# A delta-rule stage: q, k, v and decays laid out by chunk and head, rows by transposition, three weight buffers

### What is the reference?

```python
x = x + attn_a(layernorm(x)); x = x + ffn(layernorm(x))
x = x + attn_b(layernorm(x)); x = x + ffn(layernorm(x))

def attn_b(x):                                   # the delta stage
    q = causal_conv_silu(x @ Wq, ...)            # 4 taps in time, then silu; k and v alike
    g = -jnp.exp(A_log) * softplus(x @ Wfa @ Wfb + dt_bias)
    beta = sigmoid(x @ Wb)
    q = l2norm(q) * SCALE; k = l2norm(k)
    def step(S, inp):                            # S: 128 x 128 for each head
        qt, kt, vt, gt, bt = inp
        S = S * jnp.exp(gt)[..., None]
        vd = (vt - jnp.einsum('bhkv,bhk->bhv', S, kt)) * bt[..., None]
        S = S + kt[..., None] * vd[:, :, None, :]
        return S, jnp.einsum('bhkv,bhk->bhv', S, qt)
    o = scan(step, 0, (q, k, v, g, beta))
    o = o * rsqrt(mean(o * o) + EPS) * o_norm_w * sigmoid(x @ Wga @ Wgb)
    return o @ Wo
```

### What does the change do?

The conv results of q, k and v go to buffers by head (`cbuf`), and the silu writes them into other buffers ordered by chunk, head and token (`done`). Decays and their products with q and k are ordered in that way too, so that the four heads of a chunk are 128 adjacent columns. krow and vrow are four transpositions of 128 by 128 each, 32 in a unit. In `level_early`, two multiplications of VectorE become one of twice the size. One short job moves from "end" to "inner" in the slots 1, 4, 5, 12 and 13. There are three buffers for projection weights in place of four, four buffers for q, k and v in place of three, and one for `junk` in place of two.

```diff
-RING = 4
+RING = 3
-             (1, "inner"): [("vrow", k, 2, every)], (1, "end"): [("vrow", k, 3, every)],
+             (1, "inner"): [("vrow", k, 2, every), ("vrow", k, 3, every)],
-             (4, "inner"): [("turn", p, 0, every)], (4, "end"): [("turn", p, 1, every)],
-             (5, "inner"): [("turn", p, 2, every)], (5, "end"): [("turn", p, 3, every)],
+             (4, "inner"): [("turn", p, 0, every), ("turn", p, 1, every)],
+             (5, "inner"): [("turn", p, 2, every), ("turn", p, 3, every)],
-             (12, "inner"): [("krow", w, 0, every)], (12, "end"): [("dec", w2, 2, every)],
-             (13, "inner"): [("krow", w, 1, every)], (13, "end"): [("dec", w2, 3, every)],
+             (12, "inner"): [("krow", w, 0, every), ("dec", w2, 2, every)],
+             (13, "inner"): [("krow", w, 1, every), ("dec", w2, 3, every)],
...
-        qkv = sb("qkv", [P, 3, HJ, TT])
-        dec = sb("dec", [P, HJ, TT])
-        kq2 = sb("kq", [P, 2, 2, HJ, TT])
+        qkv = sb("qkv", [P, 4, HJ * TT])
+        dec = sb("dec", [P, NG, HJ, C])
+        kq2 = sb("kq", [P, 2, 2, NG, HJ, C])
...
-        junk = sb("junk", [P, 2, P])
+        junk = sb("junk", [P, P])
...
+        def cbuf(u, a):
+            n = 2 * (u % 2) if a == QQ else 2 * ((u + 1) % 2) + (a == VV)
+            return qkv[:, n].rearrange("p (j t) -> p j t", j=HJ)
+        def done(u, a):
+            n = 2 * (u % 2) + (a != KK)
+            return qkv[:, n].rearrange("p (g j t) -> p g j t", g=NG, j=HJ)
...
                 def silu(u, a, signal):
                     act.wait_ge(s["edged"], 3 * u + (2, 1, 3)[a])
-                    act.activation(qkv[:, a], qkv[:, a], ACT.Silu).then_inc(signal, 1)
+                    if a == QQ and u > 0:
+                        act.wait_ge(s["v_silu"], u)
+                    elif a == KK:
+                        act.wait_ge(s["q_silu"], u + 1)
+                    elif a == VV:
+                        act.wait_ge(s["decayed"], 2 * u + 2)
+                        wait_full(act, "level", u, 0)
+                        act.wait_ge(s["q_square"], u + 1)
+                    act.activation(by_head(done(u, a)), in_chunks(cbuf(u, a)), ACT.Silu).then_inc(signal, 1)
...
-                        act.activation(dec[:, n, :], ps[:, bank, :], ACT.Identity,
+                        act.activation(dec[:, :, n, :], ps[:, bank, :].rearrange("p (g t) -> p g t", t=C), ACT.Identity,
...
-                    for a in range(2):
-                        late = kq(u)[:, a, :, TT // 2 * side:TT // 2 * side + TT // 2].rearrange(
-                            "p j (n r m) -> p j n r m", r=2, m=m)[:, :, :, 1, :]
-                        o.done(dve.tensor_tensor(late, late, dv[:, :, :, 0, 0:1].broadcast_to([P, HJ, nb, m]), ALU.mult))
+                    o.done(dve.tensor_tensor(late, late, dv[:, :, 0, 0:1].unsqueeze(1).broadcast_to([P, 2, nb, m]), ALU.mult))
...
                 def by_rows(bank, src, g0):
                     for m in range(4):
-                        for j in range(HJ):
-                            last = pe.matmul(ps[part(j), bank, P * m:P * m + P], chunk(src, g0 + m)[:, j, :], ident,
-                                             start=True, stop=True)
+                        last = pe.transpose(ps[:, bank, P * m:P * m + P], src[:, g0 + m].rearrange("p j t -> p (j t)"), ident)
                     return last
```

More of the change, by code:

```diff
@@ L917, in delta_stage @@
         kb1 = kb1[:, 0:NG]
-        chunk = lambda ap, g: ap[:, :, C * g:C * g + C]
+        def cbuf(u, a):
[4 more added lines that the diff above has]
+            return qkv[:, n].rearrange("p (g j t) -> p g j t", g=NG, j=HJ)
+        by_head = lambda ap: ap.rearrange("p g j t -> p j g t")
+        in_chunks = lambda ap: ap.rearrange("p j (g t) -> p j g t", t=C)
         flat = lambda ap: ap.rearrange("p j t -> p (j t)")
+        flat4 = lambda ap: ap.rearrange("p g j t -> p (g j t)")
         part = lambda j: slice(C * j, C * j + C)
@@ L1069, in take_o @@
                     act.activation(val(u)[:, g, :], ps[:, OPS, mid], ACT.Copy).then_inc(s["o_read"], 1)
-                    if n >= 2:
-                        act.wait_ge(s["o_squared"], n - 1)
+                    if n >= 1:
+                        act.wait_ge(s["o_squared"], n)
                     act.wait_ge(s["o_read"], n + 1)
-                    act.activation(junk[:, n % 2, :], val(u)[:, g, :], ACT.Square,
+                    act.activation(junk[:, :], val(u)[:, g, :], ACT.Square,
                                    accum_out=oss(u)[:, g:g + 1]).then_inc(s["o_squared"], 1)
@@ L1085, in tap @@
                         if a == QQ:
-                            act.wait_ge(s["decayed"], 2 * u)
-                            wait_full(act, "level", u - 1, 0)
-                            act.wait_ge(s["q_square"], u)
+                            act.wait_ge(s["k_silu"], u)
                         elif a == KK:
@@ L1092, in tap @@
                             wait_full(act, "vrow", u - 1, 3)
-                    act.activation(qkv[:, a, j, :], ps[:, bank, :], ACT.Identity,
+                    act.activation(cbuf(u, a)[:, j, :], ps[:, bank, :], ACT.Identity,
                                    bias=par[:, h, 12 + a:13 + a], scale=par[:, h, 4 * a + 3:4 * a + 4])
@@ L1169, in _ @@
                                 act.wait_ge(s["kps"], SLOTS * (w - 1))
-                            act.activation(flat(kq(w)[:, 0]), flat(sg[:]), ACT.Ln, bias=one).then_inc(s["softplus_ln"], 1)
+                            act.activation(flat4(kq(w)[:, 0]), flat(sg[:]), ACT.Ln, bias=one).then_inc(s["softplus_ln"], 1)
                         if sl == 1 and post:
@@ L1184, in _ @@
                                 h = HJ * (w % HG) + j
-                                last = act.activation(dec[:, j, :], dec[:, j, :], ACT.Exp, scale=nega[:, h:h + 1])
+                                last = act.activation(dec[:, :, j, :], dec[:, :, j, :], ACT.Exp, scale=nega[:, h:h + 1])
                             last.then_inc(s["decay_ready"], 1)
@@ L1192, in _ @@
                                 wait_full(act, "turn", p, 3)
-                            act.activation(by_tokens(val(w)), qkv[:, QQ], ACT.Square).then_inc(s["q_square"], 1)
+                            act.activation(in_chunks(by_tokens(val(w))), by_head(done(w, QQ)), ACT.Square).then_inc(s["q_square"], 1)
                         if sl == 13 and prep:
@@ L1200, in _ @@
                                 wait_full(act, "rows", p, 3)
-                            act.activation(flat(sg[:]), flat(dec[:]), ACT.Abs).then_inc(s["softplus_abs"], 1)
+                            act.activation(flat(sg[:]), flat4(dec[:]), ACT.Abs).then_inc(s["softplus_abs"], 1)
                         if sl == 15 and ahead:
@@ L1208, in _ @@
                             act.wait_ge(s["k_silu"], w + 1)
-                            act.activation(by_tokens(kkt(w)), qkv[:, KK], ACT.Square).then_inc(s["k_square"], 1)
+                            act.activation(in_chunks(by_tokens(kkt(w))), by_head(done(w, KK)), ACT.Square).then_inc(s["k_square"], 1)
                         for at in ("long", "inner"):
@@ L1248, in convolve @@
                     h, bank = HJ * (u % HG) + j, bank_of("proj", u, i)
-                    y_ = qkv[:, a, j, :]
+                    y_ = cbuf(u, a)[:, j, :]
                     tap_ = lambda dl: dve.scalar_tensor_tensor(y_[:, dl:TT], ps[:, bank, 0:TT - dl],
@@ L1265, in edges @@
                         wait_read(dve, "proj", u, 4 * (1, 0, 2)[a] + j)
-                    dve.tensor_tensor(qkv[:, a, :, 0:3], qkv[:, a, :, 0:3], bnd(u)[:, a], ALU.add).then_inc(s["edged"], 1)
+                    dve.tensor_tensor(cbuf(u, a)[:, :, 0:3], cbuf(u, a)[:, :, 0:3], bnd(u)[:, a], ALU.add).then_inc(s["edged"], 1)
                 def boundary(u):
@@ L1296, in near_zero @@
                     o.wait(mark[("series", u, 2)])
-                    dve.tensor_scalar(flat(kq(u)[:, 1]), flat(sg[:]), 2.0 ** -8, None, ALU.is_lt).then_inc(s["series_done"], 1)
+                    dve.tensor_scalar(flat4(kq(u)[:, 1]), flat(sg[:]), 2.0 ** -8, None, ALU.is_lt).then_inc(s["series_done"], 1)
                 def choose(u):
-                    ln, mask = flat(kq(u)[:, 0]), flat(kq(u)[:, 1])
+                    ln, mask = flat4(kq(u)[:, 0]), flat4(kq(u)[:, 1])
                     o.wait(mark[("series", u, 2)])
@@ L1309, in softplus @@
                     o.wait(mark[("choose", u)])
-                    dve.scalar_tensor_tensor(flat(dec[:]), flat(dec[:]), 0.0, flat(kq(u)[:, 0]),
+                    dve.scalar_tensor_tensor(flat4(dec[:]), flat4(dec[:]), 0.0, flat4(kq(u)[:, 0]),
                                              ALU.max, ALU.add).then_inc(s["softplus_sum"], 1)
@@ L1315, in decayed @@
                     dve.wait_ge(s["decay_ready"], u + 1)
-                    dve.tensor_tensor(flat(kq(u)[:, a]), flat(qkv[:, a]), flat(dec[:]), ALU.mult).then_inc(s["decayed"], 1)
```

(39 more changed lines are left out.)

### What does the profiler show before the change?

How to read it: one execution, slowest core, us unless ns; L and a number is a source line. 1 busy time by engine, 2 the same in 40 slices (tenths; PEclk the granted TensorE clock), 3 DMA queues, 4 the chain that set the end, 5 groups by cost and what they waited for, 6 DMA issues and landing times. The chain is left out here.

```text
span 3480.7 us, 85705 instructions
## 1 busy us (share of the span) xinstructions
PE 3303.9 (95%) x37008; PEld 1592.0 (46%) x37008; DVE 2164.4 (62%) x3706; ACT 1486.1 (43%) x3401; POOL 125.9 (4%) x457
## 2 busy tenths in 40 slices
PE   7989999986889999999999999999999877999999
PEld 4444444432444454544545454444444433444443
DVE  2354515424888778788877978877897625451441
ACT  2031101104466755766675676566567533110110
POOL 0000000000000000000000000000000000000000
PEclk9999999998989999999999999999999878999999
DMA  3022222114111111121111211101211003322221
GB/s 118 0 63 73 85 79 63 46 61 157 36 29 39 41 54 39 36 72 42 42 54 39 65 36 48 42 27 50 66 42 32 18 25 120 76 73 88 64 55 61
DMA packets 99318, 196.19 MB, mean 56 GB/s; under 512 B 10248, under 2 KB 35464, under 8 KB 96384
## 3 DMA queue, kind: packets, MB, share of 16 engines
q1 hardware_dynamic: 98944, 190.71, 17.5%
HBM read 173.64 MB, written 17.04 MB: 55 GB/s over the span
## 5 line engine op out<-in xcount | busy, mean ns | idle before, releaser
L1608 PE MATMUL psum<-dl_xt,dl_wqkv 128*128 128x512 f32 x1536 | 764.3, 621 | 9.5 <-DVE dl_qkv L1250 9.5
L1250 DVE SCALAR_TENSOR_TENSOR dl_qkv<-psum,dl_par,dl_qkv 128x511 f32<-128x511 f32 (+2 forms) x576 | 428.4, 744 | 32.7 <-ACT dl_tails L1097 25.7
L481 PE MATMUL psum<-xnt_sb,wmats 128*128 128x512 f32 x896 | 408.3, 593 | 2.2 <-DVE f_partial L707 2.2
L1608 PEld LDWEIGHTS psum<-dl_xt,dl_wqkv 128*128 128x128 f32 x1536 | 262.8, 190 | 265.5 <-issue 230.3
L481 PE MATMUL psum<-f_token_sums,wmats 128*128 128x512 f32 x672 | 306.8, 592 | 0.0
L707 DVE TENSOR_TENSOR f_partial<-f_partial,psum 128x512 f32<-128x512 f32 x112 | 77.0, 687 | 310.1 <-PE psum L481 308.8
L481 PEld LDWEIGHTS psum<-xnt_sb,wmats 128*128 128x128 f32 x896 | 169.4, 190 | 217.5 <-issue 211.5
L1615 PE MATMUL psum<-dl_wo,dl_sg 128*128 128x512 f32 x512 | 257.1, 621 | 0.9 <-issue 0.8
L596 ACT ACTIVATE f_partial<-psum 128x512 f32<-128x512 f32 x32 | 19.1, 597 | 550.6 <-PE psum L481 550.6
L1093 ACT ACTIVATE dl_qkv<-psum,dl_par 128x512 f32<-128x512 f32 x192 | 148.9, 776 | 217.6 <-PE psum L1608 217.5
L537 PE MATMUL psum<-f_wdown,f_hidden_a 128*128 128x512 f32 x512 | 224.3, 592 | 0.0
(11 more groups left out here) (217 smaller groups left out, 4833.7 us busy)
## 6 DMA issues: line engine op xcount, KB each, us to landing
dl_wqkv<-in_dw_qkv SPq DMA_DIRECT2D x192, 256.0 KB, 2.6
f_wdown<-in_wdowns SPq DMA_DIRECT2D x64, 512.0 KB, 3.5
wmats<-in_wmats SPq DMA_DIRECT2D x56, 512.0 KB, 3.4
dl_wo<-in_dwo SPq DMA_DIRECT2D x16, 1024.0 KB, 5.3
f_weights_b<-f_weights_by_expert SPq DMA_DIRECT2D x24, 512.0 KB, 8.9
x_sb<-in_x SPq DMA_DIRECT2D x4, 1024.0 KB, 9.1
x_after_experts<-x_sb SPq DMA_DIRECT2D x16, 256.0 KB, 2.5
xn_transposed<-xnt_sb SPq DMA_DIRECT2D x4, 1024.0 KB, 5.8
```

Source lines behind the costliest of these rows:

```text
L481: ins = pe.matmul(ps[:, bank, :], wm[:, m % WRING, block, k, :], moving[:, k, :], start=(fresh and k == 0), stop=(last_of and k == 1), ski ...
L1250: tap_ = lambda dl: dve.scalar_tensor_tensor(y_[:, dl:TT], ps[:, bank, 0:TT - dl], par[:, h, 4 * a + 3 - dl:4 * a + 4 - dl], y_[:, dl:TT], ...
L1608: last = pe.matmul(ps[:, bank, :], wq[:, n % RING, m, :], xt[:, u // HG % 2, m, :], start=(m == 0), stop=(m == KC - 1))
```

### What were the times without the change?

| what | value |
|---|---|
| median of 3 executions | 3482.23 us (3477.02 to 3483.1) |
| the profiled execution | 3482.49 us, span 3480.7 us |
| TensorE (PE) busy | 3303.9 us, 95% |
| VectorE (DVE) busy | 2164.4 us, 62% |
| ScalarE (ACT) busy | 1486.1 us, 43% |
| matmul instructions | 37008 |
| VectorE instructions | 3706 |

### What happened to the run time?

The kernel now needs 1.6% less time.

| | before | after |
|---|---|---|
| median | 3482.66 us (3477.02 to 3483.96, 4 executions) | 3425.3 us (3422.81 to 3427.73, 4 executions) |
| the profiled execution, span | 3482.49 us, 3480.7 us | 3426.05 us, 3424.3 us |
| TensorE busy | 3303.9 us | 3244.6 us |
| matmul instructions | 37008 | 33424 |

The ratio of after to before is 0.9838, with a 95% interval of 0.9821 to 0.9855: 57 us faster. The prediction was 3439 us. (The median before is now that of four executions; that of the first three was 3482.23 us.)

A forecast was written before the change was run, and what follows sets the result against it. The prediction took TensorE to bound the delta stage. From 3482.2 us it took off 53.8 us for shorter krow and vrow jobs and added 11 us of waits for the state, giving 3439 us, range 3420 to 3464.

The forecast's parts named there:

- The bound: Delta stage: TensorE, busy 117.51 of 118 us, sets the time, so work taken from it shortens the span.
- The saving: TensorE's krow and vrow jobs: 1.01 us becomes 0.59 us, 0.42 us each, 8 jobs in 16 units, 53.8 us.
- The place of the return: Head of a unit: VectorE finishes slot 1's state addition late, so TensorE waits about 0.35 us to read it.
- The size of the return: Waits for the state: 0.35 us, as much again where the second job moved ahead; 16 x 0.7 = 11 us.
- The merged multiplication: VectorE's joined multiplications: counted as nothing, since they end no wait of TensorE.
- Ahead of the first chunk: Stretch before the delta stage's first chunk: the prediction gave it no term of its own beyond the row jobs' saving.
- The new layout, ScalarE's permuted writes and the three weight buffers: ScalarE's permuted writes and the weight buffers: counted as nothing, ending no wait of TensorE; the layout had no separate term.
- The other side: ScalarE's permuted writes slow or state additions late in four or five slots: 64 us lost, 3492 us; chance of slower 0.03.

### Why was the prediction right, and which terms were mis-sized?

The main cause is TensorE's 512 transpositions of 128 by 128 in place of 2048 products of a 32-column block with the identity. The change made the kernel 57 us faster (ratio 0.9838). With the products put back alone, on the new layout, the kernel took 3478.4 us, ratio 0.9997 to the kernel before: nothing is left of the gain. The sum of the prediction was 53.8 us saved, 11 us given back, 3439 us; measured were 3425.3 us, 14 us less and near the lower end of the stated range.

- The bound. It was said that TensorE bounds the delta stage, so that its work comes off the span. Right: it lost 59.3 us of busy time and the span lost 56.4 us.
- The saving. It was priced at 0.42 us for each of the 128 jobs that turn k and v from channels to tokens on partitions, from the kernel's other transposing job. Right: a unit of the delta stage is worked in 16 slots, one for each chunk of 32 tokens, and slots 13, 14 and 15, with one such job each, are 0.43, 0.42 and 0.42 us shorter, and slot 0, with two, 0.86 us. The price held because a like instruction of the same shape stood in the trace before. The Trainium skill, in "Perfetto Trace Analysis", section "Transposes", says to use the transpose for a logical transposition and not a normal matmul, and this trace agrees: with the weights and products of the old form a pair of jobs took 1.89 us, and takes 1.02 us.
- The place of the return. It was said that VectorE's list holds the state addition of slot 1, and that TensorE then waits about 0.35 us there. Right: TensorE waits 0.36 us in the trace after, and slot 1 is 0.46 us shorter where its two jobs had 0.89 us to give (7.45 to 6.56 us). With one 2.28 us pass of VectorE left out in that stretch, slot 1 fell to exactly 6.56 us.
- The size of the return: this step failed. A second 0.35 us was allowed for the jobs that moved ahead of the state step. 0.43 us a unit came back in slot 1, and nothing else: the slots 5 and 6 exchange 0.14 us. With the placement put back alone slot 1 is as long (6.99 us), and a unit's slots add up to 116.82 us, as against 116.83 us. So the term was 0.43 x 16 = 7 us and not 11 us.
- The merged multiplication was counted as nothing, "since none ends a wait of TensorE". Wrong in a small way: VectorE's residual holds TensorE's solve for u in slot 12, where TensorE waits 0.69 us after the change and 0.85 us with the multiplication split again. Two merges of 0.07 us each stand in VectorE's list ahead of it. That is worth 0.15 us a unit, 2.4 us in all.
- Ahead of the first chunk, nothing was counted beyond its four row jobs (1.7 us). It starts 4.4 us sooner (928.2 us after 932.7 us). TensorE waits often there (it is busy for 99.4 of the 124 us from 806 us on, which already belong to the delta stage), and no single part of the change carries the 4.4 us: the first chunk starts at 932.7 us with the transpositions alone, at 931.2 us with merge and placement but the old products, and at 929.4 us with either merge or placement put back. These are single traces, and with all three put back it starts at 933.2 us, so the cause stays open.
- The new layout, ScalarE's permuted writes and the three weight buffers were counted as nothing. Right: with only these left, the ratio is 1.0001 (0.9991 to 1.0010).
- The other side, 64 us lost because ScalarE's writes slow down or state additions come late in four or five slots, did not happen. The silu over 2048 columns takes 1.91 us before and after, and only slot 1 has a new wait of over 0.2 us.

The sum came out 14 us too high because its misses point the same way: 4 us of the return, 2.4 us of the merge, 2.7 us ahead of the first chunk, and 1 us of the saving (0.43 in place of 0.42 us a job). The other 4 us are not assigned to a term.

What made the transposition cheaper than the products has two parts that no run here took apart: it turns a block of 128 columns at once and not 32 of them, and it is one instruction, where a float32 product is two. An estimate from rows of these traces: a projection's instruction over 512 columns takes 1.91 / 4 = 0.48 us from start to start, which, if the cost goes with the columns, is 0.12 us for 128 of them and 0.24 us for the two instructions of a product over a full block. The four products with 32 weight columns cost as much, 1.89 / 8 = 0.24 us a block, and a transposition costs 1.02 / 8 = 0.13 us. By this estimate the gain lies in the one instruction in place of two; a full-width product with the identity was not run.

The effects do not add up one by one. The transpositions alone on the new layout gave 0.9884 (3437.82 us), everything together 0.9838, and merge and placement without the transpositions 0.9997. By the traces, merge and placement are worth about 10 us on top of the transpositions (spans of 3434.1 and 3424.3 us). Without the transpositions the spans are 3480.8 and 3474.8 us, but the timed medians (3477.99 and 3478.4 us) show nothing, and most of these 6 us has other sources: the delta stage as a whole starts 2.3 us later in the longer trace, and one unit is 2.8 us longer in it (123.0 and 120.2 us) by a single event.

That event comes in other traces too, and it is as large as some of the effects compared here. Unit 4 of the kernel after is 120.1 us long as before, and not 3 us shorter as its neighbours. TensorE was busy for 114.5 of the 118 us up to 1484 us, and for 1.82 us at the end of them it idled, waiting for nothing that the profile shows ("issue"); right behind this the granted clock was 0.57 from 1484 to 1488 us, between its two levels of 1.00 (2.4 GHz) and 0.50 (1.2 GHz), and four instructions that take 1.98 us elsewhere took 3.58 us:

```profile
1483.79 0.42 PE L1576 MATMUL psum<-dl_state,dl_kq 128*32 128x128 f32 x7 [1.82 <-issue]
1484.14 0.47 PE L1583 MATMUL psum<-dl_ubuf,dl_amat 32*32 32x128 f32 x8
1484.55 3.58 PE L1624 MATMUL psum<-dl_xt,dl_wqkv 128*128 128x512 f32 x4
```

In the trace before the same happened in unit 12 (1.77 us idle, then a clock of 0.57 from 2485 to 2489 us), which is therefore 6 us longer than after (123.0 and 116.9 us), 3 us more than the change gives in its neighbours.

### What carries over to other kernels?

Where the same trace holds the instruction that a change will use, in the same shape, read its price from start to next start, not from its length: both forms here last 0.27 us, and one costs 30 ns of the list and the other 0.13 to 0.15 us. The lengths mislead on VectorE too: by them a merge of two multiplications saves 0.148 us, by the starts 0.07 us. Then go through the slots that lose work and ask of each when the next engine's list comes free: here one of six gave half back. And do not expect the next engine's relief to be paid in full: freeing VectorE of 2.28 us in each unit gained 0.43 us in one slot and lost 0.29 us in the next, to ScalarE.

### What did the runs show of the hardware?

Transpositions of 128 by 128 in float32, back to back, cost 1.02 / 8 = 0.13 us each from start to start, with a weight load of 0.14 us beside each, while each lasts 0.27 us (median 273 ns, mean 288 ns). The Trainium skill, in "TensorE: Matmul & The Clock Gate", section "Part 4: PE-mode transpose", gives about 275 ns for one in a kernel (in bfloat16). The length agrees with the 273 ns of this trace, but what counted here is the distance from start to start. In the products with 32 weight columns, the 64 instructions of a job pair took 1.89 us, 30 ns each, though each lasts 0.27 us.

A multiplication of VectorE over 1024 columns lasts 1.226 us and one over 512 lasts 0.687 us. From start to start, one over 1024 columns takes 1.136 us of the list and two over 512 take 1.204 us, so joining two saves 0.068 us, in strided float32 with a broadcast operand (medians of 160).
